# Second edge stage of a graph network: destinations spread over the partitions by TensorE

**Trace summary.** The page is one execution under the profiler, slowest core; times in us unless marked ns, Lnnn a source line. Parts: engine busy times, 40 slices in busy tenths (PEclk is TensorE's granted clock), DMA queues, the critical chain, the costliest instruction groups (busy, mean ns, idle before and its releaser), DMA issues. The chain is left out here.

```text
span 5277.3 us, 61403 instructions
## 1 busy us (share of the span) xinstructions
PE 4110.5 (78%) x18636; PEld 3202.1 (61%) x18636; DVE 2393.5 (45%) x5179; ACT 1605.0 (30%) x3884; POOL 1831.8 (35%) x1861
## 2 busy tenths in 40 slices
PE   4869898998957675529996966399999566469998
PEld 3657686777734443319985732289888344337776
DVE  5733646435279996720003057322222566463333
ACT  2424343443334443114432320011111233213333
POOL 0067777777400001031110077777777100200000
PEclk8989899999977776659997989655555788779999
DMA  5046767676889999039974544344445999810000
GB/s 177 10 135 220 230 209 232 219 233 217 173 275 341 340 341 280 12 129 345 345 290 142 164 109 109 105 118 112 115 113 113 253 319 320 257 62 0 0 0 24
DMA packets 773830, 947.80 MB, mean 180 GB/s; under 512 B 190557, under 2 KB 704738, under 8 KB 766138
## 3 DMA queue, kind: packets, MB, share of 16 engines
q1 hardware_dynamic: 683634, 738.20, 43.5%
q0 software_dynamic: 81504, 196.85, 14.8%
q10 hardware_dynamic: 8496, 10.24, 0.6%
HBM read 599.63 MB, written 346.75 MB: 179 GB/s over the span
## 5 line engine op out<-in xcount | busy, mean ns | idle before, releaser
L541 PE MATMUL edges_ps_p_o<-edges_msg,edges_same 128*128 128x264 f32 x1600 | 553.2, 515 | 23.9 <-ACT edges_out L582 23.7
L541 PEld LDWEIGHTS edges_ps_p_o<-edges_msg,edges_same 128*128 128x128 f32 x1600 | 403.9, 261 | 154.7 <-ACT edges_out L582 39.3
L987 POOL DMA_INDIRECT mix_gathered<-table,idx_dst x416 | 420.6, 1011 | 139.4 <-issue 126.1
L987 POOL DMA_INDIRECT mix_gathered<-table,idx_src x416 | 415.9, 1000 | 135.7 <-issue 126.4
L731 POOL MEMSET combine_tab<- 128x6600 f32 x2 | 11.2, 5598 | 1127.0 <-POOLq L76 1127.0
L2269 PEld LDWEIGHTS tqueries_ps_y<-kv,tqueries_qq 128*128 128x128 f32 x1600 | 364.0, 333 | 15.7 <-issue 15.6
L2269 PE MATMUL tqueries_ps_y<-kv,tqueries_qq 128*128 128x33 f32 x1600 | 370.3, 397 | 0.0
L1111 PE MATMUL mix_ps_d<-mix_w,mix_hid 128*128 128x256 f32 x1600 | 362.8, 381 | 0.0
L1094 PE MATMUL mix_ps_u<-HT_m,mix_w 128*128 128x384 f32 (+1 forms) x1280 | 353.5, 435 | 0.0
L582 ACT ACTIVATE edges_out<-edges_ps_p_o 128x264 f32<-128x264 f32 x800 | 299.7, 391 | 160.1 <-PE edges_ps_p_o L541 142.9
L2406 DVE TENSOR_TENSOR tqueries_qq<-tqueries_ps_j,XN 128x512 f32<-128x512 f32 x200 | 137.9, 690 | 437.4 <-PE tqueries_ps_j L2255 436.1
(11 more groups left out here) (390 smaller groups left out, 7786.1 us busy)
## 6 DMA issues: line engine op xcount, KB each, us to landing
moe_w<-in_moe_blob SPq DMA_DIRECT2D x56, 2182.0 KB, 9.4
edges_rows_src<-src_rows SPq DMA_DIRECT2D x104, 1088.0 KB, 6.6
sums<-edges_out SPq DMA_DIRECT2D x100, 1088.0 KB, 7.4
src_rows<-mix_gathered SPq DMA_DIRECT2D x52, 1088.0 KB, 5.3
dst_rows<-mix_gathered SPq DMA_DIRECT2D x52, 1088.0 KB, 5.2
edges_rows_dst<-dst_rows SPq DMA_DIRECT2D x52, 1088.0 KB, 8.8
edges_dstb<-in_dst_row SPq DMA_DIRECT2D x104, 512.0 KB, 6.5
src_rows<-tqueries_gathered SPq DMA_DIRECT2D x35, 1088.0 KB
```

The costliest lines, as they stand in the source:

```text
L541: pe.matmul(p_o[0:EP, c % SLOTS_O, 0:MSG], same[b][:, c, :], msg[b][:, c, :], start=True, stop=True).then_inc(s_sum, 1)
L987: pool.indirect_dma_start(got_rows[side][n % 2][:, c, :], None, table, bass.IndirectOffsetOnAxis(ap=g[name][:, at:at + 1], axis=0)).then_i ...
```

**Old kernel.**

- time, median of 3: 5278.07 us (5274.88 to 5280.3)
- the profiled execution: 5279.13 us, span 5277.3 us
- TensorE / VectorE / ScalarE / GpSimd busy: 78% / 45% / 30% / 35%
- granted TensorE clock, mean: 0.815 of full speed
- second edge stage: first comparison at 4127.1 us, last at 4557.2 us
- one comparison (L616), 128x1024 from int32: 1226 ns
- DMA over the whole span: 947.80 MB, mean 180 GB/s

**Task.**

```python
def _L1_gnn_ref(x, W, attn_src, attn_dst, edge_index, edge_type):
    h_all = jnp.einsum('nf,rof->rno', x, W).reshape(r, n, h, d)
    src, dst = (edge_index[0], edge_index[1])
    h_src = h_all[edge_type, src]
    h_dst = h_all[edge_type, dst]
    scores = jnp.einsum('ehd,hd->eh', h_src, attn_src) + jnp.einsum('ehd,hd->eh', h_dst, attn_dst)
    scores = jnp.where(scores > 0, scores, NEG_SLOPE * scores)
    amax = jnp.maximum(jax.ops.segment_max(scores, dst, num_segments=n), 0.0)
    w = jnp.exp(scores - amax[dst])
    denom = jax.ops.segment_sum(w, dst, num_segments=n) + 1e-12
    w = w / denom[dst]
    msg = h_src * w[..., None]
    out = jax.ops.segment_sum(msg, dst, num_segments=n)
    return out.reshape(n, h * d)
```

**Patch.** In the second stage each group loads one row of 1024 destinations in f32 to one partition (4 KB) in place of `dstb`. TensorE multiplies a row of ones by it, two products of 512 columns into two banks of PSUM, ahead of the sums. The comparison reads those banks. The f32 row is made once, in the first layer's table stage, and stored to DRAM. The load of the next chunk now waits for the border step and for the spread instead of the comparison.

```diff
@@ edge_prep
+            sp.dma_start(parts_of["dst"][:, :], io["dst_row"].rearrange("o (p k) -> (o p) k", p=P)).then_inc(g["attr"], 16)
@@ gnn_table, layer 0
+                sp.dma_start(g["dst_float"].rearrange("o (p k) -> (o p) k", p=P), dst_float[:, :]).then_inc(g["split"], 16)
...
+                v.tensor_copy(dst_float[:, :], parts_of["dst"][:, :]).then_inc(s_split, 1)
@@ edges
-        dstb = [ph.sb(f"dstb{b}", [EP, GT, EP], I32) for b in range(2)]
+        if encoded:
+            dstb = [ph.sb(f"dstb{b}", [EP, GT, EP], I32) for b in range(2)]
+        else:
+            dst_row = [ph.sb(f"dst_row{b}", [1, GE]) for b in range(2)]
+            ones = ph.sb("ones", [1, EP])
+            p_b = ph.ps("p_b", [P, GE // 512, 512])
+            s_ones, s_spread = ph.sem("ones"), ph.sem("spread")
@@ load_chunk
+            else:
+                sp.dma_start(dst_row[b][:, :], g["dst_float"][:, bass.ds(n * GE, GE)]).then_inc(s_chunk[b], 16)
@@ group of SyncE
-                gate(sp, s_used[b], 2 * (k + 1), s_passed)
+                if encoded:
+                    gate(sp, s_used[b], 2 * (k + 1), s_passed)
+                else:
+                    gate(sp, s_used[b], k + 1, s_passed)
+                    gate(sp, s_spread, n + 1, s_passed)
@@ TensorE
+            def spread(n, k, b):
+
+                pe.wait_ge(s_chunk[b], 16 * loads * (k + 1))
+                pe.wait_ge(s_same, n + 1)
+                for half in range(GE // 512):
+                    mm = pe.matmul(p_b[0:EP, half, :], ones[:, :], dst_row[b][:, half * 512:(half + 1) * 512], start=True, stop=True)
+                mm.then_inc(s_spread, 1)
@@ group of TensorE
                 if encoded and after:
                     encode(n + 1, k + b, 1 - b)
+                elif after:
+                    spread(n + 1, k + b, 1 - b)
                 if before:
                     sums(n - 1, 1 - b)
@@ same_dst of VectorE
-                v.tensor_tensor(same[b][:, :, :], dstb[b][:, :, :],
-                                g["dst"][:, bass.ds(n * GT, GT)][:, :, None].to_broadcast([EP, GT, EP]),
-                                ALU.is_equal).then_inc(s_used[b], 1)
+                if not encoded:
+                    v.wait_ge(s_spread, n + 1)
+                rows = dstb[b][:, :, :] if encoded else p_b[0:EP, :, :].rearrange("p a (c e) -> p (a c) e", e=EP)
+                same_now = v.tensor_tensor(same[b][:, :, :], rows,
+                                           g["dst"][:, bass.ds(n * GT, GT)][:, :, None].to_broadcast([EP, GT, EP]),
+                                           ALU.is_equal)
+                if encoded:
+                    same_now.then_inc(s_used[b], 1)
+                else:
+                    same_now.then_inc(s_same, 1)
```

More of the change, by code:

```diff
@@ L294, in gnn_table @@
             attr, w, first_dst, ids = (parts_of[n] for n in ("attr", "w", "first", "ids"))
+            dst_float = ph.sb("dst_float", [P, EW])
             left, parts = ph.sb("left", [P, 3, EW]), ph.sb("parts", [P, SPLIT, 3, EW], BF16)
@@ L326, in _ @@
             if layer == 0:
-                sp.wait_ge(s_split, 2 * (2 * SPLIT - 1) + 1)
+                sp.wait_ge(s_split, 2 * (2 * SPLIT - 1) + 2)
+                sp.dma_start(g["dst_float"].rearrange("o (p k) -> (o p) k", p=P), dst_float[:, :]).then_inc(g["split"], 16)
                 for a in range(SPLIT):
@@ L336, in _ @@
                     sp.dma_start(g["enc_w"][at:at + 1, :], w_parts[3:4, b, :]).then_inc(g["split"], 16)
-                sp.wait_ge(g["split"], 16 * SPLIT_LOADS)
+                sp.wait_ge(g["split"], 16 * (SPLIT_LOADS + 1))
                 sp.wait_ge(g["cleared"], 16)
@@ L358, in _ @@
                 v.memset(always[:, :], 1.0).then_inc(s_split, 1)
-                v.wait_ge(g["attr"], 48)
-                steps = 1
+                v.wait_ge(g["attr"], 64)
+                v.tensor_copy(dst_float[:, :], parts_of["dst"][:, :]).then_inc(s_split, 1)
+                steps = 2
                 for n in range(SPLIT):
@@ L482, in load_chunk @@
         def load_chunk(sp, n, b):
-            sp.dma_start(dstb[b][:, :, :].rearrange("p c e -> p (c e)"),
-                         io["dst_row"][:, bass.ds(n * GE, GE)].partition_broadcast(EP)).then_inc(s_chunk[b], 16)
+            if encoded:
+                sp.dma_start(dstb[b][:, :, :].rearrange("p c e -> p (c e)"),
+                             io["dst_row"][:, bass.ds(n * GE, GE)].partition_broadcast(EP)).then_inc(s_chunk[b], 16)
+            else:
+                sp.dma_start(dst_row[b][:, :], g["dst_float"][:, bass.ds(n * GE, GE)]).then_inc(s_chunk[b], 16)
             sp.dma_start(dstx[b][:, :], io["dst_x"][n]).then_inc(s_chunk[b], 16)
@@ L562, in _ @@
                 encode(0, 0, 0)
+            else:
+                pe.wait_ge(s_ones, 1)
+                spread(0, 0, 0)
             groups(pe, group)
@@ L625, in borders @@
                                 ALU.not_equal).then_inc(s_used[b], 1)
-                v.wait_ge(s_used[b], 2 * k + 1)
+                v.wait_ge(s_used[b], 2 * k + 1 if encoded else k + 1)
                 v.tensor_scalar(pen[:, 1:EP], pen[:, 1:EP], -BIG, None, ALU.mult).then_inc(s_pen, 1)
@@ L680, in _ @@
             v.sem_inc(s_below, 1)
+            if not encoded:
+                v.memset(ones[:, :], 1.0).then_inc(s_ones, 1)
+                v.sem_inc(s_same, 1)
             if encoded:
@@ L2604, in build @@
         g["enc_w"] = sb("enc_w", [ENC_K, D], BF16)
+        g["dst_float"] = dram("dst_float", [1, EPAD + 2 * GE])
         attr_parts = nc.dram_tensor("attr_parts", [ENC_K, EPAD + 2 * GE], BF16).ap()
@@ L2613, in build @@
             parts_of = {"attr": sb("attr", [P, 3, EW], to=part), "w": sb("enc_w_in", [4, D], to=part),
-                        "first": sb("first_dst", [P, ET], to=part), "ids": sb("node_ids", [P, NT], to=part)}
+                        "first": sb("first_dst", [P, ET], to=part), "ids": sb("node_ids", [P, NT], to=part),
+                        "dst": sb("dst_in", [P, EW], I32, to=part)}
             edge_prep(nc, io, g, clear, xs, parts_of, [(X[:, :, :], io["x"].rearrange("(t p) f -> p t f", p=P)), (iota8[:, :], io["iota"][:, 0:R].partition_broadcast(P))])
```

**Effect.** Run time went up by 3.2%.

The kernel became slower: 5454.85 us (median of 4, 5441.71 to 5458.84) against 5279.18 us, a ratio of 1.0319 with a 95% interval of 1.0305 to 1.0334. By the medians that is 176 us more (the ratio alone makes it 168 us), outside the range forecast (5252 to 5324 us).

A forecast was written before the change was run, and what follows sets the result against it. Transfers bound the old second edge stage (8.83 us a group), TensorE the new: 6.97 + 1.85 - 0.52 = 8.3 us at full clock, 8.8 us at clock 0.93. So no change worth the name: 5281 us, range 5252 to 5324.

The forecast's parts named there:

- The transfers set the pace before: Second edge stage: transfers take 8.83 us a group; without the 512 KB 7.2 us, giving back 81 us over 50 groups.
- TensorE takes that back: Second edge stage: two products ahead of the sums add 1.85 us, hide 0.52 us; TensorE's loop becomes 8.3 us at full clock.
- The clock will be about 0.93: TensorE's mean clock in the second edge stage, expected from 0.96 in the keys stage, against 0.85 before.
- The clock's share of time turns into a time per group: Second edge stage: 14% of the time at 14 us and 86% at 8.3 us a group give 8.8 us.
- If it goes wrong, the clock stays where it was: Strongest way to slower: clock 0.82 to 0.85, loop 9.5 to 9.7 us, kernel about 5318 us; slower by over 0.2%: 0.40.
- Reading the accumulators may be a little slower: Second edge stage: the comparison may read the accumulators a little slower than SBUF; no size given.
- the converted row costs about 2 us once: Preparing the converted row of destinations was to cost about 2 us, once in the kernel.
- The rivals: Other explanations for the slowdown: gap or larger load whatever the rows; or PSUM, load order, transfers. No chances given.

**Why the prediction was wrong.**

The main cause: TensorE's clock fell. In the second edge stage it went from 0.83 to 0.69 of full speed. Two things share the loss about equally: the gap of 2.65 us in each group, in which TensorE waits for VectorE and which the kernel before had too, and the new spreading products behind it, which contract over one partition. In 30 of 50 groups the clock had fallen to 1.2 GHz by the time the spread began behind the gap, so that the spread took 3.8 us in place of 2.0; in nearly all the others it fell under the spread. The message sums behind the spread then took 5.2 to 6.9 us, 6.2 on the mean, in place of 3.7. With the products over 128 partitions and the gap filled with unused 128-partition products, the clock was 1.00 and the ratio to the kernel before fell from 1.0319 to 0.9957. That difference, 3.6% or 191 us, is what the clock took; in the stage it is 12.17 against 8.50 us a group, 180 us.

Point by point:

- *The transfers set the pace before, and their share alone would give 81 us.* Right, with 72 us measured. With the repeated destinations not transferred and no product in their place the kernel took 5207.48 us against 5279.94 us, at 7.25 us a group (forecast 7.2).
- *TensorE takes that back, because the products lie inside the loop.* Right, and the size for full clock was near: forecast 8.3 us a group, measured 8.50 us with the clock at 1.00. From the kernel without products (ratio 0.9860, held by its transfers) to this one (0.9957) that is 51 us for having the columns in the loop. By the ratios, -74 us for the transfers, +51 us for the columns and +191 us for the clock make 168 us (0.0319 x 5279); the medians differ by 176 us.
- *The clock will be about 0.93, since in the keys stage it was 0.96 with TensorE 67% busy, wide products and short gaps.* This is the step that failed. TensorE was 78% busy in the stage (465.87 of 596 us) and the clock was 0.69. The products of the keys stage contract over 128 partitions; these contract over one. With only the number of partitions changed to 128, the kernel took 5345.9 us in place of 5454.85 us. The gaps were not much unlike, 2.34 us there and 2.65 us here. A nearer likeness stood in the same trace: the first edge stage of the kernel before, which runs the same sums behind products over 30 partitions and gaps of 2.3 to 2.7 us, at a clock of 0.73 (1490 to 2050 us). A gap of the keys stage, and then one group of the first edge stage:

```profile
3302.92 1.06 PE L2107 MATMUL tkeys_ps_pairs<-tkeys_kk,v 128*33 128x512 f32 x4 [2.34 <-DVE tkeys_kk L2151]
1801.45 0.60 PE L533 MATMUL edges_ps_p_e<-enc_w,edges_attr 30*128 30x256 bf16 x4
1802.62 1.09 PE L533 MATMUL edges_ps_p_e<-enc_w,edges_attr 30*128 30x256 bf16 x4 [0.57 <-ACT edges_enc L573]
1803.64 6.81 PE L541 MATMUL edges_ps_p_o<-edges_msg,edges_same 128*128 128x264 f32 x16
```

- *The clock's share of time turns into a time per group by mixing groups wholly at half clock (14 us) with groups wholly at full clock (8.3 us).* This was too kind as well. By that mix a clock of 0.69, 62% of the time at half speed, makes 11.1 us a group; 12.17 us were measured, another 50 us or so over the stage. The mix lets the gaps take their share of the half clock, but the trace shows 1.00 in the gap and 0.50 under the products.
- *If it goes wrong, the clock stays where it was, near 0.82 to 0.85, and the kernel takes 5318 us.* The direction was right, the size not. The worst case took the old clock of this stage as a floor. But the old products of the stage were all over 64 or 128 partitions, and nothing in the trace made that clock a floor once a one-partition stretch was set between the gap and the sums.
- *Reading the accumulators may be a little slower, and the converted row costs about 2 us once.* The comparison took 1224 ns from PSUM and 1225 ns from SBUF. The first comparison of the first stage came at 1482.9 us before and between 1477.5 and 1494.4 us in the seven kernels with the conversion, so its cost is within the scatter.

The rivals: with the transfer put back, read from SBUF, and the products still running the kernel took 5460.65 us, so neither PSUM nor the smaller transfers made the loss. The new wait of the loads did not either: it is still there in the kernel with the ratio 0.9957. The gap without the products does not do it: there the clock was 0.94. With the products in the loop, the gap and their one partition each cost the clock. With the spread over 128 partitions and the gap left open the ratio was 1.0121 and the clock 0.83; with the gap filled over 128 partitions and the spread over one it was 1.0140 and 0.82; with both mended 0.9957 and 1.00. So either one alone takes 1.6 to 2.0%, 87 to 105 us. Filling the gap with the same columns over one partition left the ratio at 1.0325.

The Trainium skill's page "TensorE: Matmul & The Clock Gate", Part 1, says that the throttled clock is the default and that activity releases it. The trace agrees where the spread and the filling both ran over 128 partitions, with 1.00 in the stage. Taken as a matter of how busy TensorE is in the records, it would have put the one-partition filling, 90% busy, at full clock and so near 5269 us; it measured 0.67 and 5465 us.

Left open: where between one and 128 partitions the change lies, and whether the number of rows or the values in them count. The added rows held ones, against zero weights in the spread and against an identity in the filling; both helped. The one-partition filling had ones as weights and not the identity, so it differs from the other in the values too. The kernel without products reused the first group's destinations in all groups, so its matrices differ from those of the others; whether that touches its clock of 0.94 was not tested.

**What to carry to other kernels.**

Before you move work from DMA to TensorE, ask what it does to the clock of the work behind it: here products over one partition cost their columns and, behind a gap, the clock of what followed. When you carry a clock over from another stage, compare the partitions of the products as well as busy share and gaps, and look for the stage whose loop is most alike. Do not turn a mean clock into a time as if it were spread evenly over the loop. Look at several groups before you read one as typical. Look at the clock in steps of a few microseconds: a mean of 0.69 hid that the full clock was granted in the gap and withheld under the sums and, in most groups, under the spread.

**What the hardware showed.**

- Adding 128-partition products that nothing reads made the changed kernel faster: from a ratio of 1.0319 to 1.0140. The same with one partition: 1.0325.
- The gap and the one-partition products each cost about the same: of the ratios 1.0319, 1.0121, 1.0140 and 0.9957, the first has both, the second only the gap, the third only the one-partition spread, the last neither.
- The trace can show 1.00 through a gap and half clock from the first product behind it: 1.00 from 4310 to 4312 us, 0.59 from 4312 to 4314 us, with the 64x64 transpose at 0.34 us in place of 0.24.
- A busy TensorE in the records is no sign of a full clock: 90% busy at 0.67, 83% busy (330.03 of 400 us) at 1.00.
- The transfers of 512 KB a group, the pace setter before, made no difference once TensorE's loop was 12 us long: 5460.65 us with them, 5454.85 us without.
- With the smaller transfers and no added products the clock rose from 0.83 to 0.94, though TensorE was busy for 64% of the stage in both (268.65 of 420 us, 222.71 of 350 us). The runs do not show why.
